# Expert weights fetched per tile from DRAM at a register address, in place of a resident buffer and a copy

### What does this kernel compute?

```python
def reference(x, ...):
    x = x + _L0_attn_ref(_layernorm(x), ...)   # attention, 16 heads
    x = x + _L0_ffn_ref(_layernorm(x), ...)    # f0: top 1 of 8 experts
    x = x + _L1_attn_ref(_layernorm(x), ...)   # state-space scan
    x = x + _L1_ffn_ref(_layernorm(x), ...)    # f1: top 2 of 8 experts

def _L0_ffn_ref(...):                          # H = 128, I = 352, E = 8
    router_logits = jnp.einsum('sbh,eh->sbe', hidden_states, router_w)
    routing_indices = jnp.argmax(router_logits, axis=-1)
    for e in range(E):
        mask = (routing_indices == e)[..., None]
        xe = jnp.where(mask, hidden_states, 0.0)
        g = jnp.einsum('sbh,ih->sbi', xe, gate_w[e])
        u = jnp.einsum('sbh,ih->sbi', xe, up_w[e])
        ye = jnp.einsum('sbi,hi->sbh', jax.nn.silu(g) * u, down_w[e])
        out = out + jnp.where(mask, ye, 0.0)

def _L1_ffn_ref(...):                          # the same experts' form, top 2, weighted
    topw, topi = jax.lax.top_k(jax.nn.softmax(logits, axis=-1), 2)
    topw = topw / jnp.sum(topw, axis=-1, keepdims=True)
    gate = jax.nn.silu(jnp.einsum('th,eih->eti', xf, w_gate))
    up = jnp.einsum('th,eih->eti', xf, w_up)
    down = jnp.einsum('eti,ehi->eth', gate * up, w_down)
    out = jnp.einsum('eth,te->th', down, combine)
```

### Which lines change?

`w_all` and the load of all experts are gone, and so is VectorE's copy. SyncE reads the tile's expert number from SBUF into a register and issues a DMA of that expert's weights (576 KB) from DRAM straight to `w_now`. The loads of tiles 0 and 1 stand ahead of the tile loop, and in the loop the load of tile s - 1 stands ahead of the activations' load of tile s. A load waits until the ring's slot is free (`y_psum`) and until the load of two tiles before has landed (`w_in`, two semaphores). TensorE waits for the load and no longer for VectorE.

```diff
-    def weights(self, sp, A, e):
-        sp.dma_start(self.w_all[:, e, :], A[f"{self.tag}_w"][:, e, :]).then_inc(self.w_loaded, 16)
...
-            for e in range(E):
-                R.weights(sp, A, e)
             R.fill(sp, works)
             R.fill_up(sp, works, range(0, E, 2))
-            sp.wait_ge(origin_ready, 1)
+            def weights(s):
+                e = sp.value_load(expert[0:1, s:s + 1], min_val=0, max_val=E - 1)
+                if s >= RING:
+                    sp.wait_ge(y_psum, s - RING + 1)
+                if s >= 2:
+                    sp.wait_ge(w_in[s % 2], 16 * (s // 2))
+                sp.dma_start(w_now[:, s % RING, :], A[f"{tag}_w"][:, bass.ds(e, 1), :]).then_inc(w_in[s % 2], 16)
+
+            sp.wait_ge(origin_ready, 2)
+            weights(0)
+            weights(1)
             sp.wait_ge(R.rows_out, 16 * KT)
-            sp.wait_ge(R.w_loaded, 16 * (2 * E + 1))
+            sp.wait_ge(R.padded, 16 * (E + 1))
             for s in range(NS):
+                if s >= RING - 1 and s - RING + 3 < NS:
+                    weights(s - RING + 3)
                 row = sp.value_load(origin[0:1, s:s + 1], min_val=0, max_val=E * CAP + (NS - KT - 1) * P)
                 if s >= RING:
                     sp.wait_ge(xs_psum, s - RING + 1)
                     sp.wait_ge(pair_ready, s - RING + 1)
                 sp.dma_start(xs[:, s % RING, :], R.sorted_x[bass.ds(row, P), :]).then_inc(xs_in[s % RING], 16)
+            for s in range(NS - RING + 3, NS):
+                weights(s)
...
-            link(nc.vector.tensor_copy(expert[:], expert_f[:]))
+            nc.vector.tensor_copy(expert[:], expert_f[:]).then_inc(origin_ready, 1)
...
-            dve.wait_ge(R.w_loaded, 16 * (2 * E + 1))
-
-            def weights(s, r):
-
-                e = dve.value_load(expert[0:1, bass.ds(s, 1)], min_val=0, max_val=E - 1)
-                if within(s, RING):
-                    dve.wait_ge(y_psum, s - RING + 1)
-                nc.vector.tensor_copy(w_now[:, r, :], w_all[:, bass.ds(e, 1), :]).then_inc(w_ready, 1)
-
...
             def step(s, r, q):
 
-                if within(s, 0, NS - 2):
-                    weights(s + 2, (r + 2) % RING)
                 if within(s, 0, NS - 1):
                     hidden(s + 1, (r + 1) % 2)
 
-            weights(0, 0)
-            weights(1, 1)
             hidden(0, 0)
...
-            def gate_up(s, r):
+            def gate_up(s, r, q):
 
                 k = r % 2
-                pe.wait_ge(w_ready, s + 1)
+                pe.wait_ge(w_in[k], 16 * (2 * q + r // 2 + 1))
                 pe.wait_ge(xsT_ready, s + 1)
```

More of the change, by code:

```diff
@@ L777, in __init__ @@
         self.pair_y = nc.dram_tensor(f"{tag}r_pair_y", ((self.KT + self.SPARE) * P, D), F32, kind="Internal").ap()
-        self.consts_ready, self.w_loaded = sem("consts_ready"), sem("w_loaded")
+        self.consts_ready, self.padded = sem("consts_ready"), sem("padded")
         self.mv_ready, self.std_ready, self.xn_ready = sem("mv_ready"), sem("std_ready"), sem("xn_ready")
@@ L787, in buffers @@
         sb = lambda name, shape, dt=F32: ctx.enter_context(self.nc.sbuf_tensor(f"{self.tag}r_{name}", shape, dt))
-        self.w_all, self.pad, self.pad_at = sb("w_all", [P, E, 3 * IP]), sb("pad", [P, self.SPARE, ROW]), \
-            sb("pad_at", [P, E], I32)
+        self.pad, self.pad_at = sb("pad", [P, self.SPARE, ROW]), sb("pad_at", [P, E], I32)
     def numbered(self, w):
@@ L826, in fill @@
         sp.dma_start(self.sorted_x[E * CAP:, :].rearrange("(k p) d -> p k d", p=P),
-                     self.pad[:, E:, :]).then_inc(self.w_loaded, 16)
+                     self.pad[:, E:, :]).then_inc(self.padded, 16)
     def fill_up(self, eng, works, experts):
@@ L834, in fill_up @@
             row = eng.value_load(self.pad_at[0:1, e:e + 1], min_val=0, max_val=E * CAP - P)
-            eng.dma_start(self.sorted_x[bass.ds(row, P), :], self.pad[:, e, :]).then_inc(self.w_loaded, 16)
-    def weights(self, sp, A, e):
-        sp.dma_start(self.w_all[:, e, :], A[f"{self.tag}_w"][:, e, :]).then_inc(self.w_loaded, 16)
+            eng.dma_start(self.sorted_x[bass.ds(row, P), :], self.pad[:, e, :]).then_inc(self.padded, 16)
     def stats_of(self, dve, w, x_sb, link, t0, t1):
@@ L985, in region_ffn @@
         KT, NS = R.KT, R.NS
-        w_all, steps, ident = R.w_all, R.steps, R.ident
+        steps, ident = R.steps, R.ident
         w_now = sb("w_now", [P, RING, 3 * IP])
@@ L1003, in region_ffn @@
         p_y = ps("p_y", [P, D])
-        origin_ready, pair_ready, w_ready = sem("origin_ready"), sem("pair_ready"), sem("w_ready")
+        origin_ready, pair_ready = sem("origin_ready"), sem("pair_ready")
+        w_in = [sem("w_in0"), sem("w_in1")]
         if top_k == 2:
@@ L1061, in _ @@
                     sp.dma_start(out[b].rearrange("(n p) d -> p n d", p=P),
-                                 x_sb[:, b * TT:(b + 1) * TT, :]).then_inc(R.w_loaded, 16)
-                sp.wait_ge(R.w_loaded, 16 * (2 * E + 1 + B))
+                                 x_sb[:, b * TT:(b + 1) * TT, :]).then_inc(R.padded, 16)
+                sp.wait_ge(R.padded, 16 * (E + 1 + B))
         @block.vector
@@ L1312, in step @@
                 if within(s, 0, NS - 1):
-                    gate_up(s + 1, (r + 1) % RING)
+                    gate_up(s + 1, (r + 1) % RING, q + (r + 1) // RING)
                 if within(s, 0, NS - 2):
@@ L1319, in _ @@
             turn_in(1, 1, 0)
-            gate_up(0, 0)
+            gate_up(0, 0, 0)
             run_steps(pe, step)
```

### Where does the old version spend its time?

The page is one execution under the profiler, slowest core; times in us unless marked ns, Lnnn a source line. Parts: engine busy times, 40 slices in busy tenths (PEclk is TensorE's granted clock), DMA queues, the critical chain, the costliest instruction groups (busy, mean ns, idle before and its releaser), DMA issues. The chain is left out here.

```text
span 749.4 us, 13573 instructions
## 1 busy us (share of the span) xinstructions
PE 571.1 (76%) x4424; PEld 437.7 (58%) x4424; DVE 508.0 (68%) x1038; ACT 374.7 (50%) x766; POOL 348.9 (47%) x326
## 2 busy tenths in 40 slices
PE   2278999999889509974689989989979430699990
PEld 0145556556455309971377877777867320699990
DVE  7477777686786235645489889889898881365653
ACT  2124666665456304434677877786646210344442
POOL 6305032060000533552389778777783377255551
PEclk9998999999999758995999999999999655799995
DMA  3705014031000382211231320320330721122216
GB/s 89 188 21 166 5 49 125 3 124 49 2 2 3 121 251 56 64 39 56 83 103 43 109 90 29 115 85 30 128 99 1 278 77 61 48 65 58 64 43 178
DMA packets 52264, 59.96 MB, mean 80 GB/s; under 512 B 6032, under 2 KB 39632, under 8 KB 52208
## 3 DMA queue, kind: packets, MB, share of 16 engines
q1 hardware_dynamic: 46656, 50.15, 21.9%
q0 software_dynamic: 4160, 8.37, 3.4%
q10 hardware_dynamic: 1392, 0.74, 0.4%
HBM read 35.94 MB, written 10.51 MB: 62 GB/s over the span
## 5 line engine op out<-in xcount | busy, mean ns | idle before, releaser
L1565 POOL TENSOR_TENSOR m_inflow<-m_dx,m_b_all 128x1024 f32<-128x1024 f32 x64 | 152.2, 2401 | 55.9 <-DVE m_state L1528 22.7
L1528 DVE TENSOR_TENSOR_SCAN m_state<-m_decay,m_inflow 128x1024 f32<-128x1024 f32 x64 | 145.1, 2280 | 17.9 <-POOL m_inflow L1565 7.4
L1751 PEld LDWEIGHTS m_z<-pack_later_f,m_state 128*128 128x128 f32 x1024 | 125.4, 195 | 39.1 <-issue 25.2
L1751 PE MATMUL m_z<-pack_later_f,m_state 128*128 128x128 f32 x1024 | 128.3, 279 | 11.8 <-DVE x_sb L1517 6.5
L362 DVE TENSOR_REDUCE a_row_max<-a_mx 128x2 f32<-128x256 f32 (+3 forms) x128 | 102.2, 819 | 45.7 <-PE a_mx L679 45.4
L534 ACT ACTIVATE a_probs<-a_st 128x512 f32<-128x512 f32 x160 | 92.0, 596 | 77.2 <-PE a_st L651 75.4
L1682 ACT ACTIVATE m_decay<-m_rate,m_a_neg 128x511 f32<-128x511 f32 x128 | 83.5, 693 | 21.4 <-DVE m_state L1528 21.2
L677 PE MATMUL a_mx<-a_KA,a_QA 96*128 96x128 bf16 (+3 forms) x256 | 66.8, 314 | 22.9 <-DMA a_QA<-a_parts 13.6
L1135 DVE TENSOR_TENSOR f_hid<-f_sg,f_p_u 128x384 f32<-128x384 f32 x62 | 34.4, 554 | 57.2 <-PE f_p_u L1297 57.2
L649 PE MATMUL a_st<-a_QA,a_KA 99*128 99x512 bf16 (+3 forms) x256 | 66.3, 304 | 5.8 <-ACT a_probs L534 5.7
L1247 POOL DMA_INDIRECT f1r_pair_y<-f_y,f_pair x39 | 39.8, 1019 | 40.6 <-ACT f_y L1199 40.2
(11 more groups left out here) (252 smaller groups left out, 1045.4 us busy)
## 6 DMA issues: line engine op xcount, KB each, us to landing
m_b_all<-m_b_kept SPq DMA_DIRECT2D x64, 256.0 KB, 3.2
a_QA<-a_parts SPq DMA_DIRECT2D x44, 128.0 KB
a_KA<-a_parts SPq DMA_DIRECT2D x44, 128.0 KB
f0r_w_all<-in_f_w SPq DMA_DIRECT2D x8, 576.0 KB, 7.9
f1r_w_all<-in_f_w SPq DMA_DIRECT2D x8, 576.0 KB, 7.3
f_xs<-f1r_sorted_x SPq DMA_DIRECT2D x39, 66.0 KB, 1.9
f_back<-f1r_pair_y SPq DMA_DIRECT2D x8, 256.0 KB, 4.7
f_xs<-f0r_sorted_x SPq DMA_DIRECT2D x23, 66.0 KB, 1.9
```

The lines of the kernel that those rows point to most:

```text
L1528: nc.vector.tensor_tensor_scan(state[:, i % 3, :, :].rearrange("p h t -> p (h t)"), decay[:, i % 2, :, :].rearrange("p h t -> p (h t)"), i ...
L1565: nc.gpsimd.tensor_tensor(inflow[:, k, :, :], dx[:, b % 2, :, :], b_all[:, k, :] .rearrange("p (o t) -> p o t", o=1) .broadcast_to([P, HAL ...
L1751: last = mm(z[:, i % 2, t * P:(t + 1) * P], state[:, i % 3, half, t * P:(t + 1) * P], w_out[:, half, :], start=(half == 0), stop=(half == ...
```

### How long did it take before?

| what | before |
|---|---|
| median of three runs | 755.18 us (752.77 to 756.14) |
| the profiled execution's own time | 751.19 us |
| its span | 749.4 us |
| PE busy | 571.1 us (76%) |
| DVE busy | 508.0 us (68%) |
| ACT busy | 374.7 us (50%) |
| POOL busy | 348.9 us (47%) |
| bytes moved by DMA | 59.96 MB, mean 80 GB/s |

### What happened to the run time?

Change in run time: +3.2%.

The changed kernel takes 777.59 us (median of four runs, 774.94 to 781.86) against 755.21 us for the kernel before on the same chip (four runs too, one more than in the table above): ratio 1.0316, 95% interval 1.0259 to 1.0372. It is slower by 22.4 us. The profiled execution of the changed kernel took 775.36 us, with a span of 773.5 us, 24.1 us longer than before.

The account below looks back on a forecast made before the run. TensorE was taken to bound both loops at 2.2 us a tile; 2.6 us after the change gives 25 us, plus 1 us per loop start, less 2 us in f0: about +26 us, 781 us (766 to 808 in 8 of 10).

Parts of the forecast that it names:

- TensorE bounds both loops at 2.2 us a tile: Both tile loops: TensorE is busy throughout at the full clock, a tile of 19 matmuls per 2.2 us.
- VectorE's copy of 0.76 us: Tile loops: the copy mostly waited for a free slot, so removing its 0.76 us per tile brings nothing back.
- SyncE's round becomes 1.2 + 1.35 = 2.55 us: Tile loops: SyncE's issues per tile, with a register read, take 2.55 us, longer than TensorE's 2.2 us.
- a load's 4.2 us of landing and 0.5 us of issue: Tile loops: a load issued two tiles before use needs 4.7 us, 2.35 us a tile, more when engines are shared.
- 2.6 us a tile result: Tile loops: the pace taken for the changed kernel, costing 0.4 x 62 = 25 us.
- each loop starts 1 us later: Start of each tile loop: the load of tile 2 stands behind three activation loads, costing 1 us.
- f0's head gives 2 us back: Head of f0: first activations no longer wait behind the loads of all experts, 2 us gained.
- its second limit: Tile loops: a weight load's landing plus issue within two tiles, 2.35 us a tile or more.
- the limit put first: Tile loops: SyncE's round of issues per tile, 2.55 us.

### Why the time came out as it did

The main cause is the time from the issue of a weight load to its landing, 4.8 to 5.5 us in the chain of waits of f1's loop, together with how late a load may go out. A load waits for the load of two tiles before, and it waits for a slot, which a down product frees only two tiles before the slot's next use. Either makes two tiles take one landing and what stands around it, about 5.2 to 5.4 us, which is 2.6 us a tile where TensorE's work fills 2.2. SyncE's queue waited 12.6 us for loads (26 times) and 6.4 us for slots (15 times) in the two loops. The smaller part of the loss is SyncE's round itself, which without any wait is 2.28 us a tile and so already longer than TensorE's. Over 62 tiles the whole loss is 24 us in the profiled execution, 7.9 in f0's loop and 15.7 in f1's. It was shown from both sides. With eight slots and four loads in flight, and the same bytes and issues, the kernel took 760.76 us (1.0097 of the kernel before, where the change alone stands at 1.0316); with eight slots and two in flight it took 775.47 us, and with four slots and four in flight 775.7 us. With half the bytes per load, which land in 3.0 us, it took 759.6 us. In the first and the last of these SyncE's queue waited for hardly any load or slot, its weight issues stood 2.35 us apart on average in f1, and what they still lose is its round.

Point by point, what had been forecast:

- That TensorE bounds both loops at 2.2 us a tile, and that VectorE's copy of 0.76 us was off the path so that its removal brings nothing there: right within the noise of the time. VectorE's busy time fell from 508.0 to 460.6 us, 47.4 us, which is 62 copies. With no copy, half the bytes and a fixed expert for each tile, TensorE was busy for all of each 20 us stretch, and the kernel took 752.3 us, 0.9995 of the kernel before (0.9965 to 1.0024). Its trace shows a small gain that the forecast did not have: f1's turns reach from the first to the last in 83.0 us and not 84.4. Before, most turns stood 2.12 us apart and every fourth some 2.4 (663.40, 665.71, 667.87, 669.99, 672.11, 674.53 us); without the copy all but one stand less than 2.2 apart from the third turn on. What of that is the copy was not taken apart.
- That SyncE's round becomes 1.2 + 1.35 = 2.55 us and sets the pace first: wrong, and the term was mis-sized. A weight issue with its register read takes 1.14 us, as one for activations does, so the round is 2.28 us. The forecast added a read of 0.85 us (1.2 less 0.35) and a plain weight issue of 0.5 us. Measured without waits, the issue without a read stood 0.38 us behind the one ahead of it, so the read is about 0.76 us. The round does exceed TensorE's 2.2 us, as forecast, but by 0.1 and not 0.35 us. With the read taken out and a round of about 1.5 us the kernel still took 773.16 us. SyncE is the second limit and is worth less: with half the bytes a tile took 2.33 us and SyncE held the chain; taking the read out too gave 2.18 us, and 752.3 us where it had been 759.6.
- That a load's 4.2 us of landing and 0.5 us of issue allow 2.35 us a tile, and more when loads share the engines: the right mechanism, put second where it is first, and too small. The 4.2 us were the shortest landing in a batch of eight (median 7.9 us), and loads in the chain of f1's loop took 4.8 to 5.5 us. The wait for the load of two tiles before, a limit of the same size as the slot's, was not in the sum at all.
- That 2.6 us a tile result: right in size (2.58 and 2.62 measured), though it had been reached by a round of SyncE that is too long and rounded up. 0.4 x 62 = 25 us against 23.6 in the loops.
- That each loop starts 1 us later because the load of tile 2 stands behind three activation loads: wrong. The third tile's gate product, the first to use that load, began 6.5 us after the first turn before and 6.6 us after in f1, and 6.9 and 5.7 us in f0. In f0 its load went out at 278.95 us, before the first turn at 280.30. The 1.2 us that f0 gains here go with the clock: TensorE's granted clock was 0.53 on average from 280.2 to 286.0 us before and 0.69 from 280.3 to 286.0 after.
- That f0's head gives 2 us back: wrong. The first activations were issued 2.7 us earlier (275.65 against 278.33 us), but the first turn began at 280.30 against 280.19 us. The weights of tiles 0 and 1, 1.2 MB, now stand ahead of them in the same queue, issued from 273.10 us on, so the first activations landed some 4.5 us after their issue and not 1.9. This is read from the two traces; no run took it apart.

The three misses in small terms (+1 us for each of two loops, -2 us) cancelled, and the pace, which carries the sum, came out right by its second limit, and partly by luck: the limit put first was 0.27 us too long, and rounding it up gave the 2.6 us that the other limit set.

The Trainium skill's page "DMA: Bandwidth & Descriptors", section "Anatomy of one DMA", gives for DMAs issued from GpSimd a fit of 2.0 us plus the bytes at 436 GB/s; these loads are issued from SyncE. As an estimate by that page, 576 KB would land in 3.4 us and 288 KB in 2.7 us. The small load's 3.0 us here is near it, the large one's 5.0 us is not, with another load beside it and 270 GB/s in all, and the measurement decides.

Behind the waits stands SyncE's round, and the DMA engines are near it. With eight slots and four loads in flight the engines were 0.97 to 1.00 busy at 307 to 311 GB/s, and f1 still took 2.37 us a tile, 0.15 more than before. In that run SyncE's weight issues stood 2.35 us apart in f1, without a wait for a load or a slot. With half the bytes and engines only 0.70 busy they stood 2.35 us apart too, and a tile took 2.33 us. So nearly all of the 0.15 us is SyncE's queue, and full DMA engines account for some 0.04 us a tile (2.37 less 2.33, an estimate). No run had four loads in flight and a shorter round, which would show where the engines alone bind.

The page "DMA: Bandwidth & Descriptors" of the Trainium skill, in "Specifications", puts one core's limit on HBM at about 358 GB/s, half of what the stack gives to two cores. No run here reached it: the largest 20 us stretch was 311 GB/s, activations and result rows included, with the DMA engines 0.98 busy.

### What carries over to other kernels?

A resident buffer and a cheap copy on an engine that has time can be worth their place: one load per expert then serves all of its tiles. Before a copy is traded for a load per tile, three figures belong beside the loop's pace: the landing time under load divided by the number of loads that may be in flight (here 5.2 / 2 = 2.6 us), the landing time divided by the distance in tiles from a freed slot to its next use (here 2.6 us too), and the issuing engine's round (2.28 us). In this kernel the largest of them was the new pace, and the ring and its semaphores had to be deepened together, since either alone gave nothing clear of the noise. The issuing queue's waits tell which figure it is: for a load, for a slot, or none at all, and then it is the round.

A distance between two issues is a cost only where the queue did not wait in it. With half the bytes and a fixed address weight issues stood some 0.97 us behind the activations', which was TensorE's pace; free of waits it was 0.38 us.

### What did the runs show of the hardware?

- A DMA share of 0.90 did not mean a full DMA system: with four loads allowed in flight and eight slots the same bytes moved at 308 and not 272 GB/s, at a share of 0.97 to 1.00, and a load landed in 4.8 us in the median.
- A load of 66 KB for f0 landed in 1.9 us (median) with no weight loads in the loop, and in 3.8 us between weight loads of 576 KB in the same queue.
- Half the bytes took the landing from 5.0 to 3.0 us.
- An issue on SyncE costs about 1.14 us of its queue with a register read and about 0.38 us without one, of which the issue instruction itself is 0.34 us or a little more. Eight issues at fixed addresses in a row, without waits between them, had taken 4.15 us in the kernel before.
